# A graph layer's edge loop: VectorE's sum of the dot products moved ahead of the wide products, the one-hot comparison moved to the end

### What is the reference?

```python
h = maximum(layernorm(x), 0)
xs, xv = h[:, :64], h[:, 64:].reshape(n, 32, 3)
x1s, x1v = (linear maps of xs and xv, gated by node scalars)
weight = silu(edge_length_embedded @ W_fc1) @ W_fc2     # 10 -> 100 -> 192
w0, w1, w2, w3 = (64, 64, 32 and 32 columns of weight)
gs, gv = x1s[edge_src], x1v[edge_src]                   # gather
mid0a = w0 * gs * e_s
mid0b = w3 * einsum('euc,ec->eu', gv, e_v) / sqrt(3)    # the dot products
mid1a = w1[:, :, None] * gs[:, :, None] * e_v[:, None, :]
mid1b = w2[:, :, None] * gv * e_s[:, :, None]
agg = segment_sum(concat(mid0a, mid0b, mid1a, mid1b), edge_dst) / 4
out = x + (linear maps of agg, gated) * C_X + (linear maps of xs, xv, gated) * C_S
```

### Which lines change?

The sum of the dot products goes to the place right behind the vector products. The comparison for the next pair stays last, and now it signals `prod_ready`, which the sum did before. `wts_free`, signalled by the comparison before, now comes from the tile sum of a pair's second tile on TensorE, and starts at a count of four, not three. `len_free`, signalled by two tile sums in every two quads before, now comes from a second map in each quad.

```diff
@@ ScalarE
-            act.sem_inc(wts_free, BP - 1)
+            act.sem_inc(wts_free, BP)
@@ VectorE, pair
                 if h:
                     op.then_inc(idx_free, 1)
+                take(dve, dot_done)
+                nc.vector.tensor_reduce(prod[:, n, :, 0, S:MID], dot[:, h].rearrange("p j c u -> p j u c"),
+                                        AX.X, ALU.add)
                 for j in range(2):
                     op = nc.vector.tensor_tensor(prod[:, n, j, :, 0:S], wts[:, n, j, :, 0:S],
                                                  G[:, n, j, 0:S].unsqueeze(1).to_broadcast([P, 4, S]), ALU.mult)
                 op.then_inc(g_free, 1)
-                take(dve, dot_done)
-                nc.vector.tensor_reduce(prod[:, n, :, 0, S:MID], dot[:, h].rearrange("p j c u -> p j u c"),
-                                        AX.X, ALU.add).then_inc(prod_ready, 1)
                 take(dve, prod_free)
-                make_hot((n + 1) % BP, bass.ds(g * BT + (n * 2 + 2), 2)).then_inc(wts_free, 1)
+                make_hot((n + 1) % BP, bass.ds(g * BT + (n * 2 + 2), 2)).then_inc(prod_ready, 1)
@@ VectorE, ahead of the loop
             take(dve, prod_free)
-            make_hot(0, slice(0, 2)).then_inc(wts_free, 1)
+            make_hot(0, slice(0, 2))
@@ TensorE, tile_sum
-                freed = {(0, 1), (1, 1)}
                 op = nc.tensor.matmul(bank_c[:, bass.ds(q, 1), 0:FEAT].rearrange("p o f -> p (o f)"),
                                       hot[:, n, j, :], prod[:, n, j].rearrange("p c f -> p (c f)"),
                                       start=False, stop=True, skip_group_check=True)
-                if j == 0:
-                    op.then_inc(prod_free, 1)
-                elif (n, j) in freed:
-                    op.then_inc(len_free, 1)
+                op.then_inc(wts_free if j else prod_free, 1)
@@ TensorE, ahead
                 else:
                     take(pe, b_free)
-                    second_map(s, 0)
+                    second_map(s, 0, len_free)
```

### Where does the old version spend its time?

One profiled execution on the slowest core, in us unless ns is written; L12 is line 12 of the kernel. 1 busy time (PEld: TensorE's weight loads), 2 busy tenths in 40 slices (PEclk: granted clock), 3 DMA queues, 4 the chain that ended last, 5 costly groups with the idle time before them and its releaser, 6 DMA issues. The chain is left out here.

```text
span 2228.3 us, 65892 instructions
## 1 busy us (share of the span) xinstructions
PE 2136.6 (96%) x10121; PEld 1489.7 (67%) x10122; DVE 1741.9 (78%) x5505; ACT 1851.2 (83%) x7078; POOL 1598.0 (72%) x1595
## 2 busy tenths in 40 slices
PE   7979999999999999999999999999999999999998
PEld 7956666666666666666666666666666766667776
DVE  8857777777777777777778788878788888888887
ACT  5868888888888888888888888888888888888886
POOL 1057777777777777777777777777777777777764
PEclk9979999999999999999999999999999999999999
DMA  5523232232333333333333333333333333333333
GB/s 181 156 64 69 69 69 67 69 70 69 72 71 74 76 70 74 73 73 78 74 78 78 72 78 79 78 75 79 77 79 76 80 83 78 76 81 76 81 79 63
DMA packets 252917, 176.31 MB, mean 79 GB/s; under 512 B 147965, under 2 KB 223462, under 8 KB 252894
## 3 DMA queue, kind: packets, MB, share of 16 engines
q0 software_dynamic: 75792, 129.45, 23.8%
q1 hardware_dynamic: 147792, 30.28, 6.9%
q10 hardware_dynamic: 29310, 16.31, 2.6%
HBM read 159.80 MB, written 16.05 MB: 79 GB/s over the span
## 5 line engine op out<-in xcount | busy, mean ns | idle before, releaser
L391 POOL DMA_INDIRECT G<-x_table,idx x1568 | 1588.2, 1013 | 539.9 <-issue 390.5
L461 ACT ACTIVATE work<-bank_b,attr 128x96 f32<-128x96 f32 x6272 | 1513.2, 393 | 326.1 <-ACTq L219 313.7
L893 PE MATMUL bank_c<-work 128*128 128x384 f32 x3136 | 1183.0, 497 | 30.1 <-PEq L219 20.1
L893 PEld LDWEIGHTS bank_c<-work 128*128 128x128 f32 x3136 | 549.4, 190 | 334.2 <-issue 148.4
L822 PEld LDWEIGHTS bank_b<-wfc,hid 128*128 128x128 f32 x3148 | 548.3, 191 | 225.2 <-issue 57.7
L822 PE MATMUL bank_b<-wfc,hid 128*128 128x192 f32 x3148 | 646.3, 328 | 15.3 <-PEq L219 15.1
L724 DVE TENSOR_TENSOR work<-work,G 128x256 f32<-128x256 f32 x1568 | 592.9, 419 | 0.0
L718 DVE TENSOR_TENSOR dot<-G,work 128x192 f32<-128x192 f32 x784 | 280.7, 358 | 378.7 <-DVEq L219 331.2
L709 DVE TENSOR_TENSOR work<-iota_f,rel 128x256 f32<-128x256 f32 x785 | 327.5, 417 | 30.0 <-DVEq L219 28.8
L728 DVE TENSOR_REDUCE work<-dot 128x64 f32<-128x192 f32 x784 | 285.9, 365 | 0.0
L719 DVE TENSOR_TENSOR work<-G,work 128x192 f32<-128x192 f32 x784 | 276.0, 352 | 0.0
(11 more groups left out here) (89 smaller groups left out, 648.1 us busy)
## 6 DMA issues: line engine op xcount, KB each, us to landing
G<-x_table,idx POOLq DMA_INDIRECT x1568
lens<-in_len_T SPq DMA_DIRECT2D x396, 20.0 KB
xin<-in_x SPq DMA_DIRECT2D x14, 560.0 KB, 5.6
x_table<-nodes SPq DMA_DIRECT2D x14, 560.0 KB, 3.3
xw<-in_x ACTq DMA_DIRECT2D x98, 80.0 KB
out<-outs ACTq DMA_DIRECT2D x97, 80.0 KB
idx<-in_src_q SPq DMA_DIRECT2D x396, 2.0 KB
attr<-in_attr_q SPq DMA_DIRECT2D x394, 8.0 KB
```

What stands on the lines that cost most here:

```text
L391: pool.indirect_dma_start(out=G[:, n, j, :], out_offset=None, in_=x1, in_offset=bass.IndirectOffsetOnAxis(ap=idx[:, s, h * 2 + j:h * 2 + j ...
L461: op = nc.scalar.activation(wts[:, r, j, c, :], bank_b[h][:, col:col + MID], ACT.Copy, scale=attr[:, s, 2 * h + j, c:c + 1])
L893: op = nc.tensor.matmul(bank_c[:, bass.ds(q, 1), 0:FEAT].rearrange("p o f -> p (o f)"), hot[:, n, j, :], prod[:, n, j].rearrange("p c f -> ...
```

### What were the times without the change?

| | before |
|---|---|
| median of 3 runs | 2235.45 us (2234.03 to 2236.63) |
| profiled execution, its time | 2230.17 us |
| its span | 2228.3 us |
| PE busy (matmuls) | 2136.6 us, 96% |
| ACT busy | 1851.2 us, 83% |
| DVE busy | 1741.9 us, 78% |
| POOL busy | 1598.0 us, 72% |
| gathers (L391) | 1588.2 us in 1568 instructions |
| granted TensorE clock, mean | 0.993 of full speed |

### Did it help?

New time over old: 1.0050, so close to no change.

The changed kernel takes 2247.66 us, the median of 5 runs (2242.81 to 2248.78), against 2235.45 us before (5 runs, 2232.5 to 2240.54). The ratio is 1.0050, with a 95% interval of 1.0034 to 1.0066: the change costs about 12 us. The profiled execution took 2244.61 us, with a span of 2242.7 us and the same mean granted clock as before, 0.993.

A forecast was written before the change was run, and what follows sets the result against it. The prediction took GpSimd's gathers to pace most of the kernel, with TensorE falling behind from 1800 us. It added 0.4 us for the later `prod_ready` to 2235.45 us, giving about 2236 us, range 2226 to 2246.

The forecast's parts named there:

- The step that failed: Release of the lengths, `len_free`: moves about one and a half pairs at most, with loads a quad ahead; no time added.
- Neither limit is touched: Whole loop: GpSimd's gathers pace most of it, TensorE falls behind from 1800 us; the change touches neither.
- The later `prod_ready`: VectorE's signal to TensorE: leaves 0.3 to 0.4 us later per pair, doesn't accumulate, costs about 0.4 us once at the end.
- The rival: Last 400 us: TensorE's cycle without slack, 0.4 us per four pairs, costs about 15 us, giving 2250 us; slower 0.23.

### Why was the prediction wrong?

The forecast was 2236 us, within 2226 to 2246, most likely no change. The kernel took 2247.66 us, at a ratio of 1.0050 (1.0034 to 1.0066).

**The main cause is a moved semaphore off VectorE.** With the change, the count that allows SyncE to load the next edge lengths (`len_free`) is given later, so that in the last third of the loop the load often lands only as TensorE's first maps, the products that read the lengths, need it: in 30 of 69 rounds of four pairs of edge tiles, and in none before. With that release alone put back to about its old place and the rest of the change kept, the kernel took 2233.5 us against 2232.06 us before, a ratio of 1.0004 (0.9995 to 1.0014). With that release alone moved in the kernel before, it took 2241.25 us, a ratio of 1.0044 (1.0027 to 1.0060). Released later still, so that every first map waits for a whole load, the kernel took 2620.89 us (one run).

**The step that failed** is the one sentence the forecast gave to this: that `len_free` moves "about one and a half pairs at most, with loads a quad ahead". It put the loss of lead at nothing. The shift was about right: in the trace of the kernel before, the place that now gives the second count of a round comes 2.26 to 4.57 us (median 2.87, from 1450 us on) behind the one that gave it, and a pair of tiles lasts 2.76 us from 1800 to 2200 us. The lead was not looked up: there the loads landed a median of 2.5 us ahead of the first maps, less than a pair. The later release uses that up where no window of target nodes ends between it and the first maps: in one such round the load was issued 2.01 us ahead and took 1.91 us. Over the last third of the loop, 69 rounds, 9.6 us of the 13.1 us that TensorE lost stand around the first maps.

The Trainium skill, "DMA: Bandwidth & Descriptors", section "Rules for kernel authors", says to issue a transfer early and wait on its semaphore late so that its fixed time overlaps with work. The traces agree: in the kernel before a load was issued 5.77 us ahead of its first maps, and no first map from 1800 to 2200 us met the landing; in the changed kernel one was issued 2.01 us ahead, and 19 of 36 met it.

**"Neither limit is touched" was half right.** The forecast took GpSimd's gathers as the limit of most of the loop. Up to about 1450 us that holds: 305 gathers before and 307 after from 600 to 1000 us. A load that lands only as it is needed costs nothing that shows there: from 200 to 1450 us 54 of 119 first maps of the kernel before start within 0.15 us of the landing, and 17 of 119 in the changed one, at the same pace. Late in the loop windows end more often (33 in 145 pairs from 1800 to 2200 us, 12 in 152 from 600 to 1000) and TensorE sets the pace, which the forecast also read from the waits. It then priced the change on TensorE by what the change does to VectorE's signals, and not by what TensorE itself waits for.

**The later `prod_ready` costs next to nothing, as forecast (0.4 us in all).** It is VectorE's signal that a pair is ready for its tile sum, the product that adds a tile into its window, and it now follows the comparison that VectorE makes last. But where TensorE is behind, a tile sum starts some 2.7 us after the signal (median in both kernels from 1450 us on), so 0.4 us isn't felt; where GpSimd is the limit, the shift doesn't add up. The run with only the lengths put back shows this together with the moved `wts_free` and the new place of the sum: a cost of at most 0.14% by its interval.

**The rival had the time for another reason.** The forecast gave 2250 us as the strongest way to a slower kernel, by a cycle from tile sum through second map and products with no slack for 0.4 us. The time came out by luck, the mechanism did not: with that 0.4 us kept and the release of the lengths alone put back, nothing was lost that stands clear of noise (2233.5 us against 2232.06).

**What stays open.** In the changed kernel 3.5 us of the loss stand around a window's end, not around the first maps. Some 2.6 us of them belong to the 12 windows that end in the pair right behind the first maps, and these go when the release is put back. No wait for another engine explains them: in these windows VectorE and ScalarE had finished what TensorE takes there at least 1.7 us earlier. How a late first map reaches that far wasn't tried. Nor was it tried why the late release costs 9.6 us at the first maps with the new order on VectorE and 3.5 us without it. The two traces, one execution each, show where it differs: in both, 55 of 69 first maps come less than 2.5 us behind the issue of the load, but the load took a median of 1.74 us in the changed kernel and 1.65 us in the kernel with the release alone moved, and 30 against 11 first maps started within 0.15 us of the landing. What made the loads slower stays open.

### What carries over to other kernels?

A diff that is named for one engine can move the release of a buffer on another: price every semaphore that changes its place, also that of a small load. The price is the lead, the time from the landing to the first use, read in the stretch where the consumer sets the pace, less the shift; here a median lead of 2.5 us met a shift of 2.26 to 4.57 us. And a loop whose work varies can have two limits in turn: a mean over the span hides the stretch in which a wait counts.

### What did the runs show of the hardware?

- A load of lengths, 20.0 KB issued by SyncE, takes 1.67 to 1.82 us from issue to its last semaphore update (medians of the five kernels, 1800 to 2200 us). The Trainium skill, "DMA: Bandwidth & Descriptors", section "Anatomy of one DMA — SWDGE (gpsimd) path", gives a fixed part of about 2.0 us for a DMA issued by GpSimd. This one, issued by SyncE, is somewhat below that; no run here tries the same load from GpSimd.
- A semaphore update added to a tile sum costs TensorE nothing that can be seen: from tile sum to second map takes a median of 1290 ns from 1750 to 2195 us with it and without it.
- A late load costs TensorE more than the wait ahead of the first maps. Where the lengths had landed over 0.4 us earlier, a tile sum starts 1.06 us behind the first maps in every round of pairs 500 to 775; where they had just landed (30 rounds of the changed kernel) it starts 1.17 us behind them on the mean, though VectorE's signal for it had come at least 2.4 us earlier.
- When TensorE had to wait about 1.7 us in every round, its mean granted clock fell from 0.993 to 0.956 of 2.4 GHz (0.94 from 200 to 600 us), so that parts of the loop ran at the lower of the two levels, 1.2 GHz: some 230 us, an estimate from the mean, against some 30 us before. The engine had stood idle 1.68 us ahead of a first map; how much of the kernel's 389 us more the clock took wasn't separated.
